# Convolution units one place later in the pairs, and a signal for each piece of the late weight split

**Trace summary.** How to read it: one execution, slowest core, us unless ns; L and a number is a source line. 1 busy time by engine, 2 the same in 40 slices (tenths; PEclk the granted TensorE clock), 3 DMA queues, 4 the chain that set the end, 5 groups by cost and what they waited for, 6 DMA issues and landing times.

```text
span 674.7 us, 11003 instructions
## 1 busy us (share of the span) xinstructions
PE 608.3 (90%) x3500; PEld 431.0 (64%) x3500; DVE 448.2 (66%) x761; ACT 394.6 (58%) x532; POOL 437.4 (65%) x371
## 2 busy tenths in 40 slices
PE   3887999999998999999998999999999998898966
PEld 1664566856686566855686566855686566665735
DVE  6895985299625985299625984299627974378535
ACT  4875655667475655667466656667477645634212
POOL 7267899369961899369961899269963897113401
PEclk9998999999998999999999999999999999999959
DMA  8320201020100201020100101020101005600001
GB/s 276 93 63 3 74 3 42 0 74 5 42 1 5 74 3 42 0 74 4 41 2 10 69 3 42 0 75 4 42 1 34 2 3 117 136 5 1 1 0 63
DMA packets 13704, 25.81 MB, mean 38 GB/s; under 512 B 6276, under 2 KB 9732, under 8 KB 13264
## 3 DMA queue, kind: packets, MB, share of 16 engines
q1 hardware_dynamic: 13360, 23.77, 12.6%
q10 hardware_dynamic: 288, 1.31, 0.5%
HBM read 22.21 MB, written 2.03 MB: 36 GB/s over the span
## 4 chain that ended last, share of the span: by engine, by line
PE 30%; POOL 29%; issue 27%; DVE 9%; ACT 2%; DMA 1%; POOLq 1%; SPq 0%; DVEq 0%; ACTq 0%
PE proj L470 9%; POOL y_all L1452 9%; POOL conv L1425 8%; PE misc L561 7%; POOL w_lo L1439 4%; PE lmat L470 4%; POOL sq_half L1460 4%; DVE conv L1033 2%; PE proj L593 2%; POOL rstd L1468 1%; DMA conv<-xT 1%; POOL wo_nw L1414 1%; PE yps L532 1%; DVE mix_all L1062 1%; PE yps L550 1%
## 5 line engine op out<-in xcount | busy, mean ns | idle before, releaser
L1425 POOL TENSOR_TENSOR conv<-conv,shifted 128x506 f32<-128x506 f32 x96 | 157.2, 1641 | 112.6 <-DVE conv L1033 112.4
L1062 DVE TENSOR_TENSOR mix_all<-mix_all,score 128x768 f32<-128x768 f32 x112 | 117.1, 1046 | 59.1 <-ACT mix_all L890 58.9
L470 PE MATMUL proj<-x_hi,w_hi 128*128 128x512 f32 x264 | 117.3, 444 | 13.3 <-DVE conv L1033 9.7
L890 ACT ACTIVATE mix_all<-lmat 128x768 f32<-128x768 f32 x112 | 90.3, 806 | 42.8 <-PE lmat L513 42.7
L1033 DVE SCALAR_TENSOR_TENSOR conv<-proj,taps,conv 128x510 f32<-128x510 f32 (+1 forms) x152 | 112.8, 743 | 2.7
L561 PE MATMUL misc<-wo_nw,y_all 128*128 128x256 f32 x448 | 104.4, 383 | 3.9 <-DVE score L1053 3.9
L470 PE MATMUL proj<-x_hi,w_lo 128*128 128x512 f32 x264 | 104.8, 397 | 0.0
L470 PE MATMUL proj<-x_lo,w_hi 128*128 128x512 f32 x264 | 104.1, 394 | 0.0
L1452 POOL TENSOR_TENSOR y_all<-y_all,gate 128x256 f32<-128x256 f32 x112 | 99.4, 895 | 0.0
L846 ACT ACTIVATE conv<-proj,taps 128x512 f32<-128x512 f32 x76 | 58.9, 775 | 68.7 <-PE proj L470 68.7
L561 PEld LDWEIGHTS misc<-wo_nw,y_all 128*128 128x128 f32 x448 | 83.4, 190 | 20.7 <-DVE score L1053 7.1
(11 more groups left out here) (209 smaller groups left out, 974.8 us busy)
## 6 DMA issues: line engine op xcount, KB each, us to landing
w_raw<-w_in SPq DMA_DIRECT2D x14, 640.0 KB, 4.5
wo_raw<-w_out SPq DMA_DIRECT2D x8, 512.0 KB, 4.2
conv<-w_v SPq DMA_DIRECT2D x4, 512.0 KB, 8.4
w_raw<-w_o SPq DMA_DIRECT2D x4, 512.0 KB, 15.8
w_raw<-w_in ACTq DMA_DIRECT2D x2, 640.0 KB, 7.3
conv<-xT SPq DMA_DIRECT2D x2, 512.0 KB, 7.6
acc<-x_rows SPq DMA_DIRECT2D x1, 1024.0 KB, 7.3
cs_l<-cs_l_dram SPq DMA_DIRECT2D x64, 9.0 KB
```

Source lines behind the costliest of these rows:

```text
L470: mm = pe.matmul(unit_bank(n, u), lhsT=w[:, j, k, :], rhs=x[:, k, half * HALF:(half + 1) * HALF], start=(i == 0), stop=(i == len(parts) - 1))
L890: act.activation(mix_all[:, q % MIXES, :], pair, ACT.Exp, scale=-1.0).then_inc(exp_done, 1)
L1062: dve.tensor_tensor(mix[q % MIXES][:, :, :, :], mix[q % MIXES][:, :, :, :], score[b % 2][:, :].rearrange("p (c l) -> p c l", c=3).unsqueez ...
L1425: pool.tensor_tensor(dst, dst, src, ALU.add).then_inc(conv_done, 1)
```

**Timings so far.**

| what | before |
|---|---|
| time, median of 3 runs | 678.36 us (675.91 to 681.91) |
| the profiled execution: its time, its span | 676.43 us, 674.7 us |
| busy PE, DVE, ACT, POOL | 90%, 66%, 58%, 65% of the span |
| granted TensorE clock, mean | 0.983 |
| PE waiting for POOL's `w_lo` | 11.5 us in 7 waits |
| POOL waiting for DVE's `taps` | 112.4 us in 48 waits |

**Computes.**

```python
proj = einsum('bld,pd->blp', hidden_states, W_in)            # gate, x, B, C, dt
hbc  = silu(conv1d(hbc, conv_w, causal, 4 taps) + conv_b)    # x, B, C
Y_diag = einsum('bhcls,bcshp->bclhp', (C_c @ B_c) * Lmat, x * dt)
# Y_off: the same sum over the earlier chunks, by a scan over states
y = Y + D * x
g = y * silu(gate)                                           # per group of 512 channels:
out_norm = g * rsqrt(mean(g * g) + eps) * norm_weight
out = out_norm @ W_out.T
```

**Patch.** Unit 6 goes from pair 8 to pair 9, unit 7 from pair 9 to pair 11, unit 8 from pair 11 to pair 12, there ahead of the output projection of batch 0. Each engine derives its order from the same table. The first two of the three pieces of the late `w_lo` now signal too, and PE waits ahead of unit 10 only for the first piece, of unit 13 for the second, of unit 15 for all. The first group's units and the last group's step are as before.

```diff
-    [("x0", 3), ("u", 6)], [("x1", 3), ("u", 7)], [("s", 3)], [("u", 8), ("q", 0)],
-    [("oa", 0), ("ob", 0)], [("u", 9), ("q", 1)], [("oa", 1), ("ob", 1)], [],
+    [("x0", 3)], [("x1", 3), ("u", 6)], [("s", 3)], [("u", 7), ("q", 0)],
+    [("u", 8), ("oa", 0), ("ob", 0)], [("u", 9), ("q", 1)], [("oa", 1), ("ob", 1)], [],
 ]
 LATE_TILES = {13: (5, 7), 14: (7, 9), 15: (9, 10)}
+LATE_PIECES = len(LATE_TILES) - 1
...
+        w_lo_piece = sem("w_lo_piece")
...
-                if u == (CONV_U if first else 2 * SPLIT_T):
-                    pe.wait_ge(w_lo_done, 2 * n + 2)
+                if first and u == CONV_U:
+                    pe.wait_ge(w_lo_done, 2)
+                elif not first:
+                    for i, (lo, hi) in enumerate(LATE_TILES.values()):
+                        if u == (2 * lo if lo == SPLIT_T else CONV_U + lo - CONV_T):
+                            if hi == NT:
+                                pe.wait_ge(w_lo_done, 2 * n + 2)
+                            else:
+                                pe.wait_ge(w_lo_piece, LATE_PIECES * n - LATE_PIECES + 1 + i)
...
-                if hi == NT:
-                    ins.then_inc(w_lo_done, 1)
+                ins.then_inc(w_lo_done if hi == NT else w_lo_piece, 1)
```

**After the run.** Change in run time: +0.93%.

| | before | changed |
|---|---|---|
| time, median | 678.34 us (675.91 to 681.91, 4 runs) | 685.02 us (683.32 to 687.01, 4 runs) |
| ratio of the runs | | 1.0093, 95% interval 1.0058 to 1.0129 |
| profiled execution: time, span | 676.43, 674.7 us | 684.88, 683.1 us |
| granted TensorE clock, mean | 0.983 | 0.973 |
| a step at full clock (`wo_nw` to `wo_nw`), the last one left out | 74.8 us twice, 74.2 us once | 75.0 us |

What follows compares the result with a forecast made beforehand. PE sets the step where the change acts, but POOL's sum of batch 2 limits the gain: 1.2 of 3.4 us kept, 8 us over seven steps, 678.4 - 8 = 670 us. Predicted 670.5 us, range 664.5 to 677.0 us.

Steps and rivals of the forecast that it cites:

- the 1.2 us a step that was forecast as a gain: PE starts batch 2's sum of squares at about 336.4 us instead of 337.60 us, keeping 1.2 of 3.4 us.
- The change takes away three waits of PE, 3.4 us a step.: PE's stops ahead of unit 6 (0.77 us), the first output projection (1.0 us) and unit 10 (1.66 us) all go.
- the wait ahead of the output projection: PE waits 1.0 us for a bank that DVE's score frees; unit 8 was to fill this wait.
- POOL's sum at 336.3 to 336.8 us: End of POOL's sum of batch 2, before at 336.32 us; PE, there at 334.2 us, waits for it.
- an add of 1.9 us: One POOL add moves from the loose stretch at 313.67 us into the full one; unit 6's taps about 2 us later.
- Behind it nothing gives this back: After PE's sum of squares of batch 2, the 1.2 us a step stays won, since ACT waits for PE.
- 8 us that were not won: Forecast gain over the seven steps, taking the kernel from 678.4 us to 670 us.
- The strongest way to the other side: 685 us: Moved adds push POOL's batch 2 sum and ACT's first gate some 1 us a step beyond 1.2 us slack; slower 0.07.

**Why the prediction was wrong.**

**The main cause.** The change took its three waits from PE, but it made POOL's sum of squares of batch 2 end 1.3 us later in the step, and the step hangs on that sum. In the changed kernel and in five variants that differ from it only ahead of the sum, and in which PE waits for it, the sum ended at 58.4 to 59.9 us of a step at full clock, and the step took 15.3 us more each time: 73.7 us with the old order of units and the new signals, 74.2 us with unit 8's taps alone taken ahead of pair 13, 75.0 us as changed, 75.2 us with the latest sum. In the kernel before, PE came to the sum only 1.3 us after it was ready, and there the step took 74.8 us. So in place of the 1.2 us a step that was forecast as a gain, the steps at full clock became 0.2 to 0.8 us longer. The rest of the loss, an estimated 3 us of 6.3, goes with a lower granted clock.

The sum is late because the change put unit 8's matmuls into pair 12, and with them, by the same table, its taps (the convolution's multiplications) on ACT and DVE behind pair 13's exponential and multiply. PE cannot start pair 13 before it has done unit 8 and 16 matmuls of an output projection; so POOL's add of unit 8 began at 49.86 us of the step instead of 45.8 us, some 9.9 us of POOL's work lie between it and the end of batch 2's sum of squares, and that ended at 59.74 us instead of 58.42 us. PE waited 1.74 us for it, more than the 1.66 us that it had waited for the weights before. With unit 8's taps alone taken ahead of pair 13, the wait fell to 0.39 us, the sum ended at 58.91 us, and the time fell to 0.994 of the kernel before, where the change as made has 1.009. The moves of units 6 and 7 have their share, as PE comes later to pair 12 by them: with these two in their old places and unit 8 alone moved, the sum ended at 58.5 or 59.1 us. Here is the chain in the changed kernel, from the timeline of all engines: PE's pair 13, its exponential on ACT, its multiply on DVE, the output rows of batch 0 and the taps of unit 8 on DVE, the add on POOL.

```profile
326.72 0.27 PE L522 MATMUL lmat<-cs_l,cs_s 102*128 102x256 bf16 x1
327.03 0.81 ACT L899 ACTIVATE mix_all<-lmat 128x768 f32<-128x768 f32 x1 [2.80 <-PE lmat L522]
...
327.88 1.49 DVE L1071 TENSOR_TENSOR mix_all<-mix_all,score 128x768 f32<-128x768 f32 x1 [2.64 <-ACT mix_all L899]
328.50 2.00 POOL L1448 TENSOR_TENSOR w_lo<-w_raw,w_hi 128x512 fp32r<-128x512 f32 x1
...
329.69 0.86 DVE L1096 SCALAR_TENSOR_TENSOR acc<-misc,rstd,acc 128x256 f32<-128x256 f32 x2
...
330.47 1.51 DVE L1042 SCALAR_TENSOR_TENSOR conv<-proj,taps,conv 128x510 f32<-128x510 f32 x2
...
332.06 1.91 POOL L1434 TENSOR_TENSOR conv<-conv,shifted 128x506 f32<-128x506 f32 x1 [0.87 <-DVE conv L1042]
```

Apart from the `w_lo` piece, which runs beside it, this is one chain, and 5.3 us pass from the matmul to the add.

**"The change takes away three waits of PE, 3.4 us a step."** Each of the three went: 0.77 us ahead of unit 6, the wait ahead of the output projection, 1.66 us ahead of unit 10. Three things were off. The first was 0.77 us in only three of the seven steps of the profile, and 0.17 us in the other four. The second was worth 0.55 us of PE's time, not 1.0 us (that was the weight load's idle time). And with pair 8 emptied, new waits of PE came, 0.42 us in pair 9, for ACT, and 0.97 us in pair 10, for DVE. PE came to the sum of squares at 58.1 us of the step, not at 56.3 us. With the old order of units and only the signals of the weight pieces added, those new waits did not come, the step took 73.7 us, and the kernel 0.990 of the time before.

**"POOL's sum at 336.3 to 336.8 us", that is 58.4 to 58.9 us of the step.** This is the step that failed: the sum ended at 59.74 us. The prediction put an add of 1.9 us into a stretch that POOL works through without a gap, yet let the sum come at most 0.5 us later, and it followed the add of unit 6 alone. That add came 2.6 us later in the step (38.4 us instead of 35.8 us), but unit 7's came 6.0 us and unit 8's 4.1 us later. It counted what POOL has to do and did not look at what releases it. In a kernel that leaves out most of unit 7's add, 1.06 us of POOL's work, POOL waited 2.11 us for DVE ahead of unit 8's add instead of 0.87 us, that add began no earlier (50.04 us), and the sum ended at 59.9 us: the limit was the arrival of DVE's result.

**"Behind it nothing gives this back, since ACT waits for PE at the first gate."** True before, not after: ACT's first gate began at 65.44 us of the step, right behind the table load, because its squares of batch 3 had waited 4.65 us for POOL. With a gate unit put ahead of the sum on PE, PE's wait for the sum fell from 1.74 to 0.39 us, but the squares waited as long as in the changed kernel (4.67 us), and the step fell by 0.3 us only.

**The clock was not in the sum.** In the two profiles the schedule makes the seven steps longer by an estimated 4.1 us. Alone that would give a median of about 682 us. Most of the rest goes with the granted clock: 0.973, 0.973, 0.978 and 0.973 in the four runs of the changed kernel, against 0.979, 0.980 and 0.979 on the mean of 19, 13 and 13 runs of the kernel before, whose own time rose by 4.9, 5.6 and 5.5 us per 0.01 of clock lost. At that slope the mean of 0.974 costs an estimated 3 us. Together that is some 7 us, against the 6.3 us that the ratio stands for; how many steps of each kind the other runs of the kernel before had is not known. Of the 14.5 us between the forecast of 670.5 us and the measured 685.0 us, the schedule makes an estimated 12 us (8 us that were not won and 4.1 us lost), and the clock the rest.

That the lower clock comes from the longer wait is not shown. In the profile of the changed kernel one fall to half clock came right behind the 1.74 us wait for the sum. The kernel with the new order alone had a wait of 3.0 us ahead of unit 10 in each step, the lowest clock (0.968 or 0.969) and a time 2.3% over the kernel before. Below that, wait and clock do not go together: 1.92 us and 0.980 in three of four runs with most of unit 7's add left out, 1.66 us and 0.979 in the kernel before, 0.39 us and 0.980 with unit 8's taps moved forward, 0.4 us and 0.978 with the signals alone. A gap does not always bring a fall: the changed kernel has seven of 1.7 to 1.8 us, and one is followed by one. Two more falls stand behind the turn of the loop, where PE waits some 2 us in both kernels, and the longest stretch, 10.2 us in place of 3.4 us, lies in the first 62 us, whose order of work is the same. So how many falls a given run meets is in part chance.

**"The strongest way to the other side: 685 us", POOL's sum pushed back behind its old time.** The time fell on 685.02 us, and the direction of the mechanism was right: the sum was 1.3 us later than before and the first gate 0.28 us. But it was given 7% and a cost of 1 us a step, where a step grew by 0.22 to 0.83 us at full clock and the clock took the rest. That the two numbers meet is luck.

**What to carry to other kernels.**

When one table sets the order of several engines, moving an entry for one engine moves it on all. Before taking such a move for free on PE, follow the moved item through every in-order queue and ask what it now stands behind; here it stood behind a result that PE itself delivers only after the next block. A queue that looks full is not thereby the limit: leave out a piece of its work and see if it only waits longer. Read a wait in every step before you multiply it: 0.77 us in one step was 0.17 us in four of seven. And where two changes come as one, time each alone: here one gave 1.0% and the other took 2% away.

**What the runs showed of the hardware.**

The mean granted clock moved the time by as much as this change of schedule: 19 runs of one and the same kernel had clocks of 0.973 to 0.983 and times of 676.9 to 684.0 us, with a slope of 4.9 us per 0.01. It does not explain all of the spread, as the six of these runs at 0.978 lay between 676.9 and 682.9 us. TensorE was at one of two levels, full (2.4 GHz) or half (1.2 GHz); in the changed kernel it fell at 420 us, right after PE had idled for 1.74 us, and rose again by 424 us while PE had been busy throughout.

The lines of the chain above also show DVE and POOL in each other's way: the multiply of pair 13 took 1.49 us and POOL's `w_lo` piece beside it 2.00 us, where the same shapes took 0.95 us (at 331.90 us) and 1.28 us (at 333.93 us) in the same step. The multiply began at 327.88 us, while POOL's add of unit 7 ran (327.27 to 328.55 us), and the `w_lo` piece began at 328.50 us, while the multiply ran. The Trainium skill, "SBUF — State Buffer", section "SBUF: two separate sides", says that a DVE instruction with two SBUF inputs and a GpSimd one that reads SBUF cannot use their shared ports at once, and the later one waits; the trace agrees, with 0.5 and 0.7 us longer.
